# Weights and normalised tiles moved across the stage boundaries of a six-block transformer kernel

### Which function is being tuned?

```python
x = x + 0.5 * lora_ffn(layernorm(x))        # ffn_a: 8 experts, rank 16, the best two
x = x + alibi_attention(layernorm(x))       # alibi: 32 heads of 16
x = x + 0.5 * lora_ffn(layernorm(x))        # ffn_c: the weights of ffn_a
x = x + 0.5 * swiglu_ffn(layernorm(x))      # ffn_d: (silu(x w1 + b1) * (x w2 + b2)) w3 + b3
x = x + wide_attention(layernorm(x))        # wide: 32 heads of 128
x = x + 0.5 * swiglu_ffn(layernorm(x))      # ffn_f: the weights of ffn_d

# lora_ffn: logits = x Wr^T; the two largest are softmaxed to weights
#   out = x Wb^T + b + 2 * sum over experts of weight * (x A^T) B^T
# alibi: softmax(q k^T / 4 + slope * position, causal) v, then w_out
# wide: softmax(q k^T / sqrt(192), causal) v, then wo, without biases
```

### What was edited?

A new shared tile, `top`, holds split weights across a boundary. For ALiBi and the two SwiGLU stages the first two weight tiles are transposed, and split, in the tail of the stage ahead; for the wide stage ScalarE and GpSimd split wq and wk of the first pair in the tail of ffn_d, and the following stage raises its semaphores at once instead. For ffn_c nothing is split ahead, but the first two tiles of its base weights are loaded ahead into `nat`. The first half's tiles for the following stage are normalised by VectorE instead of GpSimd (in ALiBi two of four). In ALiBi's tail the last reciprocal and its product are done in two halves of 256 columns, and TensorE puts one transposed tile between each two output tiles. In ffn_c the splits of the base weights come ahead of the second half's normalisation, each a tile later on TensorE. ALiBi issues two of its weight loads ahead of four others, and BEFORE has all transposes ahead of its first scores. Of the diff below the semaphore and name changes are left out.

```diff
+PREPARED = 2
+
+
+def prepared_part(top, n):
+    return tuple(top[:, 2 * n + half, :].rearrange("p (k c) -> p k c", c=P) for half in range(2))
...
+def prepare_pe(pe, w, n):
+    pe.wait_ge(w.following.s_nat[n], 16)
+    for k in range(KT):
+        ins = pe.transpose(w.psum(n)[:, k, :], w.core.nat[:, n, k * P:(k + 1) * P], w.core.ident[:])
+    ins.then_inc(w.s_t, 1)
+
+
+def prepare_hi_act(act, w, n):
+    act.wait_ge(w.s_t, n + 1)
+    act.activation(prepared_part(w.top, n)[0], w.psum(n), ACT.Copy).then_inc(w.s_hi, 1)
+
+
+def prepare_lo_dve(dve, w, n):
+    dve.wait_ge(w.s_hi, n + 1)
+    hi, lo = prepared_part(w.top, n)
+    dve.tensor_tensor(lo, w.psum(n), hi.bitcast(F32), ALU.subtract).then_inc(w.s_lo, 1)
+
+
+def lora_first_loads(core, w_base, w_router, a_stack):
+    return [(0, core.nat[:, 0, :], a_stack.rearrange("e r c -> (e r) c")), (1, core.nat[0:EXPERTS, 1, :], w_router),
+            (2, core.nat[:, 2:4, :], w_base[0:2 * P, :].rearrange("(r p) c -> p r c", p=P))]
...
+def wide_part(top, n, half):
+    return top[:, 4 * n + 2 * half:4 * n + 2 * half + 2, :].rearrange("p a (k c) -> p (a k) c", c=2 * DN)
...
+        def base_part(r):
+            natural = core.nat[:, 2 + r, :] if r < 2 else base_nat[:, r - 2, :]
+            cols = slice(r * P, (r + 1) * P)
+            return [natural[:, k * P:(k + 1) * P] for k in range(KT)], P, base_hi[:, :, cols], base_lo[:, :, cols], 2 + r // 2
+
+        LAST_B, BIAS = 3 + KT, 4 + KT
...
-        PARTS_BEHIND = {0: (2, 3), 1: (4, 5), 2: (6,), 3: ()}
+        PARTS_BEHIND = {0: (), 1: (2, 3), 2: (4, 5), 3: (6,)} if norm.begun else {0: (2, 3), 1: (4, 5), 2: (6,), 3: ()}
...
                     pool.tensor_tensor(core.x[:, t, :], core.x[:, t, :], half_bias[:], ALU.add).then_inc(s_xb, 1)
                 rstd_pool(pool, following, 0)
-                pool.wait_ge(norm.s_t, NT)
-                for t in FIRST_HALF:
-                    xn_of(pool, following, t)
...
                         norm_hi_act(act, following, FIRST_HALF[2:4])
+                        for n in range(PREPARED):
+                            prepare_hi_act(act, prepared, n)
...
                     rest_dve(dve, norm)
+                    weights_lo_dve(dve, w, BASE_PARTS)
+                    weights_lo_dve(dve, w, (UP_PART,))
+                    norm_apply_dve(dve, norm, SECOND_HALF)
                 else:
                     norm_begin_dve(dve, norm, s_x)
                     norm_lo_dve(dve, norm, FIRST_HALF)
                     weights_lo_dve(dve, w, DOWN_PARTS)
...
                         moments_dve(dve, following, FIRST_HALF)
+                        dve.wait_ge(norm.s_t, NT)
+                        norm_apply_dve(dve, following, FIRST_HALF)
...
-                        if t == 0:
+                        if t == 1:
...
+                        if t == TB + 2:
+                            for n in range(PREPARED):
+                                pe.wait_ge(following.s_lo, n + 3)
+                                prepare_pe(pe, prepared, n)
...
-SWIGLU = ([("weights", n) for n in range(4)]
+SWIGLU = ([("weights", n) for n in range(PREPARED, 4)]
...
+        wide_top = core.top
+
+        def w12_part(n):
+            return prepared_part(core.top, n) if n < 4 else prepared_part(more, n - 4)
...
                 if out is None:
+                    for n in range(2):
+                        pool.wait_ge(s_ahead_hi, n + 1)
+                        pool.tensor_tensor(wide_part(wide_top, n, 1), wide_stage(core, n),
+                                           wide_part(wide_top, n, 0).bitcast(F32), ALU.subtract).then_inc(s_ahead_lo, 1)
                     rstd_pool(pool, following, 0)
-                    pool.wait_ge(norm.s_t, NT)
-                    for t in FIRST_HALF:
-                        xn_of(pool, following, t)
...
             def _(act):
+                act.sem_inc(w.s_hi, PREPARED)
                 for kind, n in SWIGLU:
                     b, m = n // MT, n % MT
+                    if (kind, n) == ("down", 0) and out is None:
+                        act.wait_ge(s_up, B * MT)
+                        for ahead in range(2):
+                            act.wait_ge(following.s_nat[ahead], (32, 16)[ahead])
+                            act.activation(wide_part(wide_top, ahead, 0), wide_stage(core, ahead), ACT.Copy
+                                           ).then_inc(s_ahead_hi, 1)
...
+                dve.sem_inc(w.s_lo, PREPARED)
+                rest_dve(dve, norm)
...
-                    if (kind, n) == ("weights", 2):
-                        rest_dve(dve, norm)
...
                                 moments_dve(dve, following, [TB - 1])
+                                dve.wait_ge(norm.s_t, NT)
+                                norm_apply_dve(dve, following, FIRST_HALF)
...
+                pe.sem_inc(w.s_t, PREPARED)
...
-                            cols = slice(half * M + m * P, half * M + (m + 1) * P)
+                            hi, lo = w12_part(2 * m + half)
...
-BEFORE = [("q", 2, 0), ("k", 2, 0), ("xt", 4), ("xt", 5), ("scores", 4), ("xt", 6), ("xt", 7), *quarters("exp", 4),
-          ("q", 2, 1), *quarters("norm", 4), ("k", 2, 1)]
-FIRST = [s for s in PAIR if s[0] != "last_out"]
+BEFORE = [("q", 2, 0), ("k", 2, 0), ("xt", 4), ("xt", 5), ("xt", 6), ("xt", 7), ("scores", 4), ("q", 2, 1), *quarters("exp", 4),
+          ("k", 2, 1), *quarters("norm", 4)]
+FIRST = [("turn", 0), ("scores", 1)] + [s for s in PAIR[2:] if s[0] != "last_out"]
...
 LAST = ([s for s in PAIR if s not in NEXT] + [("begin_xn", 0), ("begin_xn", 1), ("out", 4), ("begin_xn", 2), ("begin_xn", 3), ("out", 5), ("begin_xt", 0), ("begin_xt", 1),
-                                               ("out", 6), ("begin_xt", 2), ("begin_xt", 3), ("out", 7)])
+                                               ("out", 6), ("begin_xt", 2), ("begin_xt", 3), ("prepare", 0), ("prepare", 1),
+                                               ("out", 7)])
...
+            if w in "qk":
+                w_hi[w], w_lo[w] = (wide_part(top, "qk".index(w), half) for half in range(2))
+            else:
+                w_hi[w], w_lo[w] = sb(f"w{w}_hi", shape, F32R)[:], sb(f"w{w}_lo", shape, F32R)[:]
...
             def _(sp):
-                for w in "vo":
-                    load(sp, w, 0)
+                load(sp, "v", 0)
+                load(sp, "o", 0)
                 for w in "qkv":
-                    sp.wait_ge(s_wlo[w], 1)
+                    if w == "v":
+                        sp.wait_ge(s_wlo[w], 1)
                     load(sp, w, 1)
...
-                for w in "qkv":
-                    weights_hi(act, w, 0)
+                for w in "qk":
+                    act.sem_inc(s_whi[w], 1)
+                weights_hi(act, "v", 0)
...
-                    weights_lo(dve, w, 0)
+                    dve.sem_inc(s_wlo[w], 1)
...
+                        elif kind == "prepare":
+                            prepare_pe(pe, prepared, step[1])
...
-        self.w_hi = {w: sb(f"{w}_hi", [P, KT, P], F32R) for w in ("wq", "wk")}
-        self.w_lo = {w: sb(f"{w}_lo", [P, KT, P], F32R) for w in ("wq", "wk")}
-        self.made_hi = {w: sb(f"{w}_hi", [P, S], F32R) for w in "qk"}
-        self.made_lo = {w: sb(f"{w}_lo", [P, S], F32R) for w in "qk"}
+        self.w_hi, self.w_lo = {}, {}
+        for n, w in enumerate(("wq", "wk")):
+            self.w_hi[w], self.w_lo[w] = prepared_part(core.top, n)
+        self.made_hi = {w: core.top[:, 4 + n, :] for n, w in enumerate("qk")}
+        self.made_lo = {w: core.top[:, 6 + n, :] for n, w in enumerate("qk")}
...
-        made = (qd.made_hi["q"], qd.made_lo["q"], qd.made_hi["k"], qd.made_lo["k"])
+        free_tiles = (qd.raw[:, 0, :], qd.raw[:, 1, :], qd.scrap[:, 0, :], qd.scrap[:, 1, :])
         for t in FIRST_HALF:
-            norm.xn[TB + t], following.xn[t] = xn[:, t, :], made[t][:].bitcast(F32)
+            norm.xn[TB + t], following.xn[t] = xn[:, t, :], free_tiles[t]
...
-                    if at >= 2:
+                    if at >= 4:
...
 
+                stage(2)
+                stage(3)
                 sp.dma_start(bias_rows[:, 0, :], b_qkv[0:2 * D].rearrange("(r p) -> r p", p=P)).then_inc(qd.s_bias, 16)
                 spread = lambda ap: ap.rearrange("(a c) -> a c", a=1).broadcast_to([P, D])
                 sp.dma_start(wv_nat[:], w_qkv[2 * D:3 * D, :].rearrange("(r p) c -> p r c", p=P)).then_inc(s_wv, 16)
                 sp.dma_start(v_bias[:], spread(b_qkv[2 * D:3 * D])).then_inc(s_v_bias, 16)
                 sp.dma_start(out_bias[:], spread(b_out)).then_inc(s_out_bias, 16)
-                stage(2)
-                stage(3)
                 write_made(("q", 0))
...
-                for w in "qk":
-                    pool.wait_ge(qd.s_made_rows[w], 48 * MADE)
-                for t in FIRST_HALF:
+                for n in range(2):
+                    pool.wait_ge(qd.s_raw_rows[n], 16 * MADE)
+                for t in FIRST_HALF[0:2]:
```

(75 more changed lines are left out.)

43 lines of the change are left out of this document (28 added, 15 removed).

### Where does the old version spend its time?

One profiled execution on the slowest core, in us unless ns is written; L12 is line 12 of the kernel. 1 busy time (PEld: TensorE's weight loads), 2 busy tenths in 40 slices (PEclk: granted clock), 3 DMA queues, 4 the chain that ended last, 5 costly groups with the idle time before them and its releaser, 6 DMA issues. The chain is left out here.

```text
span 1630.1 us, 24977 instructions
## 1 busy us (share of the span) xinstructions
PE 1554.9 (95%) x8874; PEld 1266.6 (78%) x8874; DVE 937.3 (58%) x2435; ACT 647.8 (40%) x1297; POOL 329.3 (20%) x348
## 2 busy tenths in 40 slices
PE   7899997978988999999999999999999999999899
PEld 6675543566867888888888888888888888888777
DVE  6667776466345656556556565565565655655652
ACT  2235664322313434534434445344344453443331
POOL 3313443342221201202102012021020120210030
PEclk9999996889989999999999999999999999999999
DMA  3165664121101101101101011011010110110011
GB/s 110 53 167 155 189 195 138 66 66 52 33 16 50 52 14 39 51 0 51 39 13 51 13 39 51 0 51 39 13 51 13 39 51 0 51 39 1 1 59 52
DMA packets 79318, 88.13 MB, mean 54 GB/s; under 512 B 16328, under 2 KB 49360, under 8 KB 79264
## 3 DMA queue, kind: packets, MB, share of 16 engines
q1 hardware_dynamic: 79264, 87.42, 18.2%
HBM read 68.04 MB, written 19.23 MB: 54 GB/s over the span
## 5 line engine op out<-in xcount | busy, mean ns | idle before, releaser
L1031 POOL TENSOR_TENSOR wide_wo_lo<-wide_stage_o,wide_wo_hi 128x1024 fp32r<-128x1024 f32 x16 | 38.3, 2391 | 722.2 <-ACT wide_wo_hi L1027 722.2
L57 PE MATMUL psum<-wide_wv_hi,xt_hi 128*128 128x256 f32 x512 | 145.9, 285 | 1.4 <-DVE wide_v_lo L1160 1.4
L58 PE MATMUL psum<-wide_wv_lo,xt_hi 128*128 128x256 f32 x512 | 142.7, 279 | 0.0
L59 PE MATMUL psum<-wide_wv_hi,xt_lo 128*128 128x256 f32 x512 | 142.6, 279 | 0.0
L864 ACT ACTIVATE wide_probs<-wide_probs,wide_shift 128x128 f32<-128x128 f32 (+3 forms) x256 | 140.8, 552 | 4.2 <-DVE wide_shift L855 4.2
L905 ACT ACTIVATE wide_pt_hi<-psum 128x1280 fp32r<-128x1280 f32 x64 | 79.4, 1241 | 149.1 <-PE psum L898 149.1
L1792 DVE CUSTOM_DVE_ANT_0 alibi_scrap<-psum,alibi_mask 128x512 f32<-128x512 f32 (+3 forms) x256 | 111.3, 486 | 43.3 <-PE psum L1947 42.9
L1153 DVE TENSOR_TENSOR x<-psum,x 128x512 f32<-128x512 f32 x126 | 86.8, 689 | 46.1 <-PE psum L59 42.7
L851 DVE CUSTOM_DVE_ANT_0 wide_probs<-psum,wide_mask 128x128 f32<-128x128 f32 (+3 forms) x256 | 110.4, 488 | 0.0
L57 PE MATMUL psum<-xt_hi,wide_wq_hi 128*128 128x512 f32 x256 | 104.0, 406 | 6.5 <-DVE wide_wq_lo L1031 3.9
L1702 ACT ACTIVATE alibi_probs<-psum 128x1024 f32<-128x1024 f32 (+1 forms) x96 | 84.8, 883 | 61.7 <-PE psum L1979 61.4
(11 more groups left out here) (337 smaller groups left out, 4013.2 us busy)
## 6 DMA issues: line engine op xcount, KB each, us to landing
nat<-L_attn_wq SPq DMA_DIRECT2D x32, 256.0 KB, 3.0
nat<-L_attn_wkv SPq DMA_DIRECT2D x16, 512.0 KB
wide_stage_v<-L_attn_wkv SPq DMA_DIRECT2D x16, 512.0 KB, 3.8
wide_stage_o<-L_attn_wo SPq DMA_DIRECT2D x16, 512.0 KB
alibi_ka<-alibi_k_rows SPq DMA_DIRECT2D x32, 200.0 KB
alibi_qa<-alibi_q_rows SPq DMA_DIRECT2D x32, 192.0 KB
alibi_q_rows<-alibi_q_hi SPq DMA_DIRECT2D x16, 256.0 KB, 3.1
alibi_k_rows<-alibi_k_hi SPq DMA_DIRECT2D x16, 256.0 KB, 3.1
```

Of the source, the lines that this page charges most:

```text
L57: pe.matmul(out, w_hi, x_hi, start=first, stop=False)
L58: pe.matmul(out, w_hi, x_lo, start=False, stop=False)
L59: return pe.matmul(out, w_lo, x_hi, start=False, stop=last)
```

### How long did it take before?

| | before |
|---|---|
| median of three runs | 1625.23 us (1624.03 to 1630.71) |
| the profiled execution's own time | 1631.95 us |
| its span | 1630.1 us |
| TensorE matmul busy | 1554.9 us, 95% |
| VectorE busy | 937.3 us, 58% |
| ScalarE busy | 647.8 us, 40% |
| GpSimd busy | 329.3 us, 20% |
| mean granted TensorE clock | 0.976 |

### Faster or slower?

New time over old: 0.9887, so faster.

The changed kernel takes 1608.62 us (median of 4 runs, 1600.84 to 1613.92); the kernel before, timed beside it, takes 1627.66 us (4 runs, 1624.03 to 1630.71). The ratio is 0.9887, 95% interval 0.9852 to 0.9922: 19 us faster. The profiled executions have spans of 1612.2 and 1630.1 us, 17.9 us apart, both with a mean granted clock of 0.976.

A forecast was written before the change was run, and what follows sets the result against it. TensorE was taken to set the time, busy 1554.9 of 1630.1 us. Boundary terms 2.6 + 1.5 + 2 + 7 + 2 + 2 + 1.7 + 2.5 gave 21 us, 19 kept: 1606 us, range 1597 to 1618.

The forecast's parts named there:

- The sixteen head pairs keep their order of work and stay as they are: Wide stage, two thirds of the span: its sixteen head pairs were taken as unchanged, with all gain at five stage boundaries.
- The wide stage's entry: Early splits of wq and wk give 2.6 us, the shorter xt_lo wait 1.5, and 2 of 4 us lost clock return.
- ffn_d: Tail: VectorE normalising removes a 3.7 us wait, within 7 us plus 2 of slowed matmuls shared with ALiBi; entry split 0.8.
- ALiBi's tail: Waits of 1.9 and 1.4 us go, through VectorE normalising and the halved last inverse; part of 7 us shared with ffn_d.
- The rival that ALiBi's chained transfers would stretch and end at 1630 us: ALiBi: moved loads stretch chained transfers and low clock beyond the boundaries' gain; about 1630 us; within 0.5% 0.11, slower 0.03.
- ffn_c: Two base tiles already loaded remove a 1.7 us load wait; the two LoRA stages' tails give 2 us more together.
- kept back 2 us of 21: Terms sum to 21 us, 19 kept, since VectorE is asked for more in tails it shares with the residuals.

### Why was the prediction right or wrong?

The kernel went from 1627.7 to 1608.6 us. The forecast was 1606 us, with 1597 to 1618 as the range. The total came out right, but part of its sum was wrong: it put all 19 us at the stage boundaries, and by the traces some 9 of them are somewhere else. That the time came so near to 1606 is in part luck: with the boundaries' gain alone (the ratio of 0.9925 named below) it would be about 1615 us, still in the range, and a gain that had no term in the sum closed most of the gap.

**Main cause, in two parts.** First, the work moved at the stage boundaries: all boundaries together gave some 9 us in the traces. The bulk is ffn_d, where VectorE normalises in the tail in place of GpSimd and the first weights are split ahead: 77.5 us in place of 85.2, 7.1 us of it without the faster matmuls named next. Second, some 9 us come from 512-column matmuls that run faster because of where the new shared weight tile (`top` in the diff, first_weights in the traces) lies. Kernel timed against kernel: 0.9887 with the change; 0.9925 with the change and first_weights moved by 832 bytes, which leaves every instruction's work as it was and takes the second part away. The difference, 0.0038 of 1627.7, is 6 us, a third and not a half of the gain, and the intervals (0.9852 to 0.9922 and 0.9895 to 0.9955) overlap; the trace is sharper, with 64.53 us per head pair against 65.01, times 16 some 7.7 us. To that the two SwiGLU up products add about 0.6 us each (96 matmuls at 6.7 ns). The second part is shown by experiment. The first is read from waits and clock in the traces: no run put GpSimd back or undid the early splits one by one.

**"The sixteen head pairs keep their order of work and stay as they are": the step that failed.** They kept their order, and went from 65.08 to 64.53 us each, 8.3 us over fifteen. An equal order of work was read as an equal time. The diff moves the weight tile, and the interval between matmuls follows from the two operands' addresses: with nothing else running, 226.7 to 227.0 ns where stationary and moving tile leave the same remainder modulo 256 bytes, 229.4 where the stationary one lies 64 bytes below, 232.9 to 233.7 at the other steps of 32 bytes. That holds for every one of 64 stationary tiles against four moving ones. The moving xt tiles leave 128; the weights left 192 before and leave 128 now. The Trainium skill, page "TensorE: Matmul & The Clock Gate", section "Wait — 56ns, not 53.3ns?", has 215.7 ns from start to start for warm back-to-back matmuls of 512 columns. This case's fp32r matmuls, each with a weight load of its own, show 226.7 at best; the measured figure decides. No row of the trace before could have told that one address is faster, since only one of the kinds occurs there in these products. What could be read was that 1,536 matmuls of 234 ns take their weights from a tile that the diff puts elsewhere.

**The wide stage's entry: 6 us expected, nothing came (it took 0.5 us more).** The expected terms were 2.6 us for the splits of wq and wk, 1.5 for xt_lo and 2 of clock. The wait for the splits did go (3.9 us, of which a 1.5 us barrier stays); the 2.6 us for xt_lo shrank only to 2.1. But the new order, with four transposes ahead of the scores, was taken for a gain, and it costs 6.3 us: with the old order put back and all else left, the entry took 49.6 us at full clock, against 55.9 us at 0.91 with the change and 55.4 us at 0.91 before. With the new order TensorE waits 4.2 us for wide_probs and 2.4 for wide_v_lo, and the clock is 0.66 in three stretches of 5 us, each behind a hole, an estimated loss of 5.1 us, as large as the one before. Of the 6.3 us, 1.8 are idle time and 4.5 slower matmuls. The expected 6 us was there in size (5.8 with the old order), but of another make: 1.5 us less idle time and 4.3 us less busy time, some 0.4 us of it from the faster matmuls (75 of them lie in the entry) and the rest from the clock, for which the sum had 2. The same change spent it again. The old order with the early splits was traced once; the entry took 55.6 to 56.0 us in all five traces with the new order and 54.7 to 55.4 in the three without the change.

**ffn_d: right in mechanism, larger in size.** VectorE normalises there in place of GpSimd; one tile takes it 0.5 us, against 2.1. The expectation was 3.7 us of wait and the slowed matmuls behind it, part of 9 us for this tail and ALiBi's, and 0.8 us for the split at the entry. Measured: ffn_d 85.2 to 77.5 us, the wait for the normalised tile down to 1.1 us, the 0.8 us gone, and the granted clock of the stage from 0.96 to 1.00, an estimated 3.4 us (6.8 us had been at half clock), where the sum had 2 us for both tails. It repeats: 84.2 to 85.2 us in the three traces without the change, 77.5 to 78.1 in five with it, and 79.7, of it 3.4 us at half clock, in the one with the old orders in ffn_c and the wide stage. The dip is seen in two stretches of the kernel before:

```profile
470.00:475.00 5.00, 1.35 (x6) 0.87 (x6) 1.29 (x2) 0.60 (x1) 4.81 (x4) 0.78 0.00 0
475.00:480.00 5.00, 5.00 (x15) 4.08 (x16) 0.00 (x0) 0.60 (x1) 3.91 (x2) 0.54 0.00 0
```

TensorE is busy for 1.35 us while GpSimd works for 4.81 (the last busy time), and the next 5 us run at a granted clock of 0.54. Both the hole and the dip are gone.

**ALiBi's tail: half right.** The waits of 1.9 and 1.4 us for the tiles that GpSimd normalises went. In their place came 2.6 us for xt_lo, since the first half of the last inverse still begins only when the transfer of alibi_o lands, 3.4 us after VectorE was free, and 2.3 us at the entry for alibi_bias_rows. The stage gave 2.3 us, less than it varies: it took 253 to 267 us in the traces of nine kernels, with a stretch at a granted clock of 0.50 in each, longer or shorter. The rival that ALiBi's chained transfers would stretch and end at 1630 us did not happen.

**ffn_c: +1.7 us in place of about -3** (1.7 for the load and some 1 us in its tail). The load wait of 1.7 us went as forecast, and so did the 1.2 us in the tail for GpSimd's tiles; a wait of 4.3 us for the second half's xt_lo in the middle of the stage took their place. Timeline of the kernel after:

```profile
361.59 0.90 DVE L577 SCALAR_TENSOR_TENSOR ffn_c_scaled<-ffn_c_down,ffn_c_combine 128x128 f32<-128x128 f32 x4
362.41 1.28 DVE L214 TENSOR_TENSOR xt_lo<-psum,xt_hi 128x512 fp32r<-128x512 f32 x2
...
363.24 1.68 PE L199 MATMUL psum<-ident,ffn_c_xn 128*128 128x128 f32 x8 [4.26 <-DVE xt_lo L214]
```

VectorE comes to xt_lo only after the gate arithmetic (`scaled`), and the transposes that need its PSUM bank wait. The forecast had kept back 2 us of 21 for VectorE's added load in the tails, but it is not a tail, and VectorE normalises this half in the kernel before too. It is the new order: with the old one put back (the splits and the normalisation interleaved, the base transposes a tile earlier) the 4.3 us went and one wait of 1.9 us for a base split came. That the order costs time is not shown all the same, as that stage then took 64.6 us with 20.5 us of it at half clock, against 10.2 us in the kernel after; and the stage took 61.3 to 63.5 us in the three traces without the change and 62.9 to 65.7 in the five with the change and its order. It did not gain; that it lost 1.7 us is not clear of what it varies by.

**The sum.** Expected -19; measured between the traces -17.9, of it ffn_d -7.7, the wide pairs -8.3 over 15, the pairs' rest and wide entry and end +1.2, ALiBi -2.3, ffn_f -1.5, ffn_a -1.0, ffn_c +1.7. ffn_d's and ffn_f's terms hold about 0.6 us each of the faster matmuls. ALiBi's and ffn_a's are smaller than what their time varies by in these traces.

### What carries over to other kernels?

A change that moves a tile in SBUF changes more than its order of work: compare the start-to-start interval of the same matmul in both traces first, and where TensorE bounds the kernel, lay stationary and moving tiles of 512-column fp32r products so that their addresses leave the same remainder modulo 256 bytes, and measure the products where the moved tile is the moving one too. When work is pulled out of an entry, keep the old order beside it as an experiment of its own: a gain and a loss of 6 us in the same entry look like nothing. A hole on TensorE is priced with the slower matmuls behind it (in ffn_d the clock gave more than the wait), and a new order of work with what it makes come late.

### What did the runs show of the hardware?

- The interval of fp32r matmuls with a 128 x 128 load and 512 moving columns is 226.7 to 227.0, 229.4 or 232.9 to 233.7 ns, by the two operands' remainders modulo 256 bytes, with no other engine at work and all operands zero; the wide stage's products, on real data beside busy engines, show the same steps (229.0, 230.4 and 234.2 ns on average); place in the partition, from 16 KB to 213 KB, changed none of 120 pairs. The Trainium skill, page "SBUF — State Buffer", section "SBUF: two separate sides", lists TensorE among the engines that never wait on another; the intervals here came with every other engine idle, so they are no contradiction, but the time of a matmul depends on the addresses of its two operands together. Why, no run shows.
- With 256 moving columns another rule holds, which is open: the wv products (moving tile the weights) took 11.63 us a pair with equal remainders, 11.56 with the moving tile at 0 against 128, and 11.29 to 11.49 in the kernels that left it at 192 against 128 or, once, at 64 against 0.
- Whole-kernel medians of this kernel before were 1622.4, 1623.6, 1623.4 and 1627.7 us in four series, and the stage with chained transfers varied by 14 us from execution to execution through its stretch at half clock. A difference of half a per cent was only readable stage by stage.
